# Three score banks, one bank for the chunk work with its places stretched, and V products two slots behind

## What was changed

Scores go round three banks (`score_bank(at)` is `score[at % 3]`), and a score waits for the exponential of three half tiles before, not two. `aux` becomes one bank: the statistics, the spread factors, queries, keys, the rest and V of a chunk pass through it one after another, over slots 4 to 30 of the chunk's span instead of 4 to 26. The product with V comes two slots behind the scores. GpSimd's copy of V moves from slot 4 of a head to slot 2, its normalisation for a fold goes 3 slots on, and folds, two chunks and the preparation of weights move to other slots. The same values are computed.

```diff
...
 LEAD = PER_SPAN + 1
-CHUNK_SLOT = (178, 202, 234, 266, 298, 330, 362, 394)
+CHUNK_SLOT = (180, 207, 234, 266, 298, 330, 362, 394)
 BEGIN = {CHUNKS * u + c: LAYER_SLOTS * (u - 1) + CHUNK_SLOT[c]
          for u in range(LAYERS) for c in range(CHUNKS) if CHUNKS * u + c >= LEAD}
+BEGIN.update({3: 6, 4: 42, 5: 69, 6: 109})
 CHUNK_SPAN = 32
-VALUE_SLOTS = (6, 7)
+VALUE_SLOTS = (5, 7)
 STATS_AT = 4
+SPREAD_AT = 12
+QK_AT = (14, 15, 16, 18, 19, 20)
+REST_AT = 22
+V_AT = (28, 29, 25, 26)
+TAKE_AT = (30, 27)
+SCALE_AT = (17, 21, 24)
+SPLIT_AT = (18, 22, 25)
+RESIDUE_AT = (19, 23, 26)
+STORE_AT = (21, 24, 28)
...
 FOLD_SPANS = (2, 2, 3, 4)
-FOLD_SLOT = (165, 177, 229, 293)
-LOAD_SLOT = (142, 170, 206, 270)
+FOLD_SLOT = (169, 186, 240, 304)
+LAST_THIRD = 229
+LOAD_SLOT = (142, 173, 206, 270)
+NORM_SLOT = (147, 175, 211, 275)
 HIGH = max(FOLD_HIGH)
...
-WEIGHT_SLOTS = (38, 40, 42, 44, 70, 72, 74, 76)
+WEIGHT_SLOTS = (37, 39, 41, 43, 100, 102, 104, 106)
 GAIN_SLOT = 8
-SCALE_SLOTS = (46, 81)
-BIAS_SLOTS = (78, 79, 80)
-BIAS_STORES = (84, 85, 86)
-LATE_SLOTS = range(88, 98)
+SCALE_SLOTS = (45, 111)
+BIAS_SLOTS = (108, 109, 110)
+BIAS_STORES = (112, 113, 114)
+LATE_SLOTS = range(116, 126)
 UNITS_SLOT = SLOTS - 150
...
 def begun(fold):
+    if fold == LAYERS * SPLIT - 2:
+        return LAYER_SLOTS * (LAYERS - 1) + LAST_THIRD
     return LAYER_SLOTS * (fold // SPLIT) + FOLD_SLOT[fold % SPLIT]
...
             return ctx.enter_context(nc.psum_tensor(name, [P, BANK], F32))
-        score = [bank("score0"), bank("score1")]
+        score = [bank("score0"), bank("score1"), bank("score2")]
         two = ctx.enter_context(nc.psum_tensor("two", [P, 3, BANK], F32))
...
         misc = two[:, 2, :]
-        aux = [bank("aux0"), bank("aux1")]
+        aux = bank("aux")
...
         def pair(g):
-            return score if g < LEAD and g % 2 else aux
+            if g >= LEAD:
+                return aux, aux
+            return (score[0], score[1]) if g % 2 else (aux, score[2])
+        def value_bank(g, j):
+            if g < LEAD - 1:
+                return pair(g)[j // 2], j % 2 * E
+            return aux, j % 2 * E
...
-            return score[i % 2][:, :] if u == 0 else aux[0][:, :]
-        obank = [misc, aux[0]]
+            return score[i % 2][:, :] if u == 0 else aux[:, :]
+        obank = [misc, aux]
         gbank = [score[0][:, :], score[1][:, :]]
+        def score_bank(at):
+            return score[at % 3]
...
                 for g, q in active(slot):
-                    if q in (17, 21, 24):
-                        store_part(g, (17, 21, 24).index(q))
+                    if q in STORE_AT:
+                        store_part(g, STORE_AT.index(q))
                 if slot == CONV_SLOT - 8:
...
-            def stats(g, bank):
+            def stats(g, bank, folded=0):
...
                 else:
-                    need(pe, vt_used, 2 * g)
+                    pe.wait_ge(vt_used, 2 * g)
+                    need(pe, new_ready, folded)
+                    if g == LEAD + 1:
+                        pe.wait_ge(wprep_out, 4)
+                        pe.wait_ge(scale_step, 8 * (LAYERS - 1) - 5)
+                    if g == LEAD + 3:
+                        pe.wait_ge(bes_out, LAYERS)
+                        pe.wait_ge(scale_step, 8 * LAYERS - 5)
                 for i in range(2):
...
-            def qkv(g, t, i, folded, spread_in_aux=True):
+            def qkv(g, t, i):
...
                         pe.wait_ge(image_low, 3 * (g + 1))
-                        if g == LEAD + 1:
-                            pe.wait_ge(wprep_out, 4)
-                            pe.wait_ge(scale_step, 8 * (LAYERS - 1) - 5)
-                        if g == LEAD + 2:
-                            pe.wait_ge(bes_out, LAYERS)
-                            pe.wait_ge(scale_step, 8 * LAYERS - 5)
-                        need(pe, vt_used, 2 * (g - (1 if g < LEAD else 0)))
-                        need(pe, new_ready, folded)
-                    if t == 1 and spread_in_aux:
-                        pe.wait_ge(rstd_done, g + 1)
+                        if g < LEAD:
+                            need(pe, vt_used, 2 * (g - 1))
+                        else:
+                            pe.wait_ge(rstd_done, g + 1)
+                    elif g >= LEAD:
+                        pe.wait_ge(qn_ready, 3 * g + 1)
                 w = wc[g // CHUNKS]
...
-                if j % 2 == 0:
-                    pe.wait_ge(qn_ready, 3 * g + (3 if j == 0 else 2))
+                if g < LEAD - 1:
+                    if j % 2 == 0:
+                        pe.wait_ge(qn_ready, 3 * g + (3 if j == 0 else 2))
+                elif j == 0:
+                    pe.wait_ge(vt_used, 2 * g + 1)
+                elif j == 2:
+                    pe.wait_ge(qn_ready, 3 * g + 3)
                 w = wc[g // CHUNKS]
-                o = (j % 2) * E
+                bank, o = value_bank(g, j)
                 for a, b in PRODUCTS:
                     rows = slice(0, PART_ROWS[a])
-                    last = mm(pair(g)[j // 2][:, o:o + E], x_split[rows, g % 2, b, j * P:(j + 1) * P],
+                    last = mm(bank[:, o:o + E], x_split[rows, g % 2, b, j * P:(j + 1) * P],
                               w[rows, a, 0:E], start=(a + b == 0), stop=(b == PARTS - 1))
...
-            def fold(p, part, projected):
+            def fold(p, part, projected, started=0):
...
                     pe.wait_ge(vt_used, 2 * projected)
+                    if started > projected:
+                        pe.wait_ge(pre_step, 13 * projected + 1)
                     need(pe, new_ready, p)
...
-                need(pe, exp_done, 2 * (KT * n + i) + half - 1)
+                at = 2 * (KT * n + i) + half
+                need(pe, exp_done, at - 2)
                 low, b = place(n)
...
                 for j in range(4):
-                    last = mm(score[half][32 * j:32 * j + 32, :], K6[rows, b, i * P + 32 * j:i * P + 32 * j + 32],
+                    last = mm(score_bank(at)[32 * j:32 * j + 32, :], K6[rows, b, i * P + 32 * j:i * P + 32 * j + 32],
                               Q6[rows, b, half * BANK:(half + 1) * BANK], start=True, stop=True)
...
             pe.wait_ge(setup_pool, SETUP)
+            pe.wait_ge(qn_ready, 3 * (LEAD - 1) + 2)
...
                         p1(n + AHEAD, i, half)
-                if slot:
-                    pv(*divmod(slot - 1, KT))
+                if slot > 1:
+                    pv(*divmod(slot - 2, KT))
                 if n < STEPS - 1 and i == TURN:
...
                     if 0 <= slot - begun(p) < 4:
-                        before = sum(at + 25 < begun(p) for at in BEGIN.values()) + LEAD
-                        fold(p, slot - begun(p), before)
+                        before = sum(at + TAKE_AT[0] < begun(p) for at in BEGIN.values()) + LEAD
+                        started = sum(at + STATS_AT < begun(p) for at in BEGIN.values()) + LEAD
+                        fold(p, slot - begun(p), before, started)
                 for g, q in active(slot):
                     if q == STATS_AT:
-                        stats(g, aux[1])
+                        stats(g, aux, folds_before(slot))
                 if slot in VALUE_SLOTS:
...
                 for g, q in active(slot):
-                    if q == 12:
-                        spread_rstd(g, aux[1][:, :])
-                    if q in (9, 10, 11, 14, 15, 16):
-                        m = (9, 10, 11, 14, 15, 16).index(q)
-                        qkv(g, m // 3, m % 3, folds_before(slot))
-                    if q == 18:
+                    if q == SPREAD_AT:
+                        spread_rstd(g, aux, folds_before(slot))
+                    if q in QK_AT:
+                        qkv(g, *divmod(QK_AT.index(q), 3))
+                    if q == REST_AT:
                         qkv_rest(g)
                         turn_rstd(g)
-                    if q in (21, 22, 24, 25):
-                        j = (24, 25, 21, 22).index(q)
-                        v_tokens(g, j)
+                    if q in V_AT:
+                        v_tokens(g, V_AT.index(q))
                 if slot in WEIGHT_SLOTS:
...
                     spread_den(n - 1)
-            pv(STEPS - 1, KT - 1)
+            for i in (KT - 2, KT - 1):
+                pv(STEPS - 1, i)
             spread_den(STEPS - 1)
...
                         image_high_part(g, q - 2)
-                    if q == 12:
-                        take_rstd(g, aux[1][:, :])
-                    if q in (14, 18, 21):
-                        high_part(g, (14, 18, 21).index(q))
-                    if q == 19:
+                    if q == SPREAD_AT + 1:
+                        take_rstd(g, aux[:, :])
+                    if q == REST_AT + 1:
                         take_rtok(g)
-                    if q in (23, 26):
-                        take_v(g, (26 - q) // 3)
+                    if q in SPLIT_AT:
+                        high_part(g, SPLIT_AT.index(q))
```

(44 more changed lines are left out.)

## The program it belongs to

```python
for wr, br, wqkv, we, be in layers:            # three
    cols = unfold(t)                           # D = 32*9 = 288 rows, 4096 tokens
    xr = wr @ layernorm(cols) + br             # E = 144
    q, k, v = split(wqkv @ xr)                 # 8 heads of 18
    # 4 spans of 1024 tokens, each attends to itself
    attn = softmax(einsum('bhsnd,bhsmd->bhsnm', q, k) * SCALE)
    o = einsum('bhsnm,bhsmd->bhsnd', attn, v)
    t = fold(we @ o + be + cols)               # 3 x 3 overlap-add, next layer's image
x = x + t0 + elu(conv3x3(t) + b)               # t0: the normalised x
```

## Where the time went without the edit

| what | value |
|---|---|
| time, median of 3 runs | 1705.57 us (1705.17 to 1710.01) |
| the profiled execution | 1707.58 us, span of its slowest core 1705.8 us |
| TensorE matmul busy | 1481.8 us, 87% of the span |
| VectorE busy | 1266.0 us, 74% |
| ScalarE busy | 1152.2 us, 68% |
| GpSimd busy | 335.3 us, 20% |
| exponentials (1536, mean 685 ns) | 972.7 us |
| maxima (1536, mean 683 ns) | 1005.1 us |
| products with V, first and last start | 106.2 and 1572.1 us |

### Profiler output for the unedited kernel

The page is one execution under the profiler, slowest core; times in us unless marked ns, Lnnn a source line. Parts: engine busy times, 40 slices in busy tenths (PEclk is TensorE's granted clock), DMA queues, the critical chain, the costliest instruction groups (busy, mean ns, idle before and its releaser), DMA issues.

```text
span 1705.8 us, 55706 instructions; the slowest of 8 cores (1686.0 to 1705.8 us)
## 1 busy us (share of the span) xinstructions
PE 1481.8 (87%) x23466; PEld 596.3 (35%) x23466; DVE 1266.0 (74%) x2567; ACT 1152.2 (68%) x2037; POOL 335.3 (20%) x380
## 2 busy tenths in 40 slices
PE   3799999998898998999989889989999988978399
PEld 1523333333333333333333333323333333222166
DVE  4688878887587787788887686877888875964243
ACT  2247777886686786788887677777788865957110
POOL 3301201221312221220130331032022232210000
PEclk9779999999899999999999999999999999989689
DMA  4220112122313122121132131131111242114220
GB/s 113 79 68 27 45 49 92 48 85 67 97 52 89 49 67 91 35 63 53 35 106 82 54 108 55 50 92 51 51 32 54 57 111 85 53 46 92 56 57 5
DMA packets 89212, 110.95 MB, mean 65 GB/s; under 512 B 35810, under 2 KB 61018, under 8 KB 88833
## 3 DMA queue, kind: packets, MB, share of 16 engines
q1 hardware_dynamic: 87233, 106.99, 21.9%
q10 hardware_dynamic: 1728, 0.39, 0.1%
HBM read 80.77 MB, written 25.97 MB: 63 GB/s over the span
## 4 chain that ended last, share of the span: by engine, by line
PE 48%; ACT 14%; issue 9%; DVE 9%; DMA 9%; SPq 6%; POOL 4%; ACTq 0%; POOLq 0%; DVEq 0%
PE score L1025 12%; ACT Pt L1275 12%; PE wsum L1036 12%; PE aux L959 5%; DVE mxs L1574 5%; PE aux L982 5%; DMA tq<-t_pad 5%; PE aux L1003 4%; PE score L1191 3%; POOL OPc L1835 3%; PE two L1015 2%; SPq L660 1%; SPq L666 1%; ACT late_img L1313 1%; PE aux L969 1%
## 5 line engine op out<-in xcount | busy, mean ns | idle before, releaser
L1574 DVE TENSOR_REDUCE mxs<-two 128x1 f32<-128x512 f32 x1536 | 1005.1, 683 | 285.3 <-PE two L1015 280.2
L1275 ACT ACTIVATE Pt<-score,escale 128x512 f32<-128x512 f32 x1536 | 972.7, 685 | 341.9 <-PE score L1025 334.6
L1025 PE MATMUL score<-Q,K 56*32 56x512 f16 x6144 | 554.4, 391 | 78.7 <-ACT Pt L1275 52.8
L1015 PE MATMUL two<-K,Q 54*32 54x512 f16 x6144 | 561.4, 395 | 17.7 <-DVE mxs L1574 17.5
L1036 PE MATMUL wsum<-Pt,Vh 128*32 128x256 f32 x6144 | 501.0, 398 | 41.6 <-POOL Vh L1817 38.7
L1025 PEld LDWEIGHTS score<-Q,K 56*32 56x32 f16 x6144 | 130.5, 89 | 474.9 <-ACT Pt L1275 371.2
L1036 PEld LDWEIGHTS wsum<-Pt,Vh 128*32 128x32 f32 x6144 | 122.3, 108 | 286.3 <-issue 240.6
L1015 PEld LDWEIGHTS two<-K,Q 54*32 54x32 f16 x6144 | 129.5, 89 | 52.4 <-DVE mxs L1574 51.1
L1817 POOL COPY Vh<-Vall 128x144 f32<-128x144 f32 x96 | 29.8, 316 | 590.9 <-PE wsum L1036 562.9
L959 PE MATMUL aux<-x_split,w_split 128*128 128x512 f32 (+1 forms) x322 | 120.1, 474 | 0.0
L1835 POOL TENSOR_TENSOR OPc<-OPc,Rb 120x396 f32<-120x396 f32 (+2 forms) x66 | 67.5, 1064 | 166.0 <-DMA tq<-t_pad 166.0
(11 more groups left out here) (194 smaller groups left out, 966.8 us busy)
## 6 DMA issues: line engine op xcount, KB each, us to landing
qkp<-parts SPq DMA_DIRECT2D x48, 256.0 KB, 2.2
o_pad<-On SPq DMA_DIRECT2D x384, 20.6 KB
blocks<-t_pad SPq DMA_DIRECT2D x112, 65.8 KB, 2.3
blocks<-t_pad SPq DMA_DIRECT2D x56, 131.5 KB, 2.8
Q<-qkp SPq DMA_DIRECT2D x96, 72.0 KB
K<-qkp SPq DMA_DIRECT2D x96, 72.0 KB
Rb<-rden_pad SPq DMA_DIRECT2D x36, 185.6 KB
blocks<-t_pad SPq DMA_DIRECT2D x28, 197.2 KB, 2.9
```

What stands on the lines that cost most here:

```text
L1015: last = mm(ring_bank(at)[32 * j:32 * j + 32, :], Q6[rows, b, i * P + 32 * j:i * P + 32 * j + 32], K6[rows, b, half * BANK:(half + 1) * BA ...
L1025: last = mm(score[half][32 * j:32 * j + 32, :], K6[rows, b, i * P + 32 * j:i * P + 32 * j + 32], Q6[rows, b, half * BANK:(half + 1) * BANK ...
L1275: act.activation(Pt[:, i % 4, half * BANK:(half + 1) * BANK], score[half][:, :], ACT.Exp, scale=escale[:, n // (SPLIT * HEADS):n // (SPLIT ...
L1574: dve.tensor_reduce(mxs[:, n % 2, half, i:i + 1], ring_bank(ring(n, e)), AX_X, ALU.max).then_inc(max_done, 1)
```

## Timing with the edit

The edit saved 3.4% of the run time.

The changed kernel takes 1648.78 us (median of 5 runs) against 1705.57 us: the ratio is 0.9659, 95% interval 0.9635 to 0.9683, so 3.4% or about 57 us less. Its profiled execution spans 1644.9 us on the slowest core.

A forecast was written before the change was run, and what follows sets the result against it. It took TensorE, busy 54.3 of 60 us in attention, as tightest. Copy 34, folds 11 and bank 25 made 70 us, less 12 of cost, plus 7 for the clock: 1706 - 65 = 1641 us, range 1603 to 1685.

The forecast's parts named there:

- The copy, forecast at 34 of 38.7 us: GpSimd's copy of V, put ahead of three of four normalisations per layer and read a slot later, saves 34 of 38.7 us.
- The clock, forecast at 7 us more: From 920 to 980 us: steadier matmuls hold the granted clock nearer 1.00 than 0.94, for 7 us.
- The later folds, forecast at 11 of 13.6 us: TensorE's waits for the normalised fold input: folds 4 to 11 slots later save 11 of 13.6 us.
- what was forecast as 4 us: Chunk at slot 180: the later folds squeeze it behind the fold loads, costing 4 us.
- The third score bank, forecast at 25 of 52.8 us: Attention slots: TensorE runs half a slot further ahead of ScalarE, saving 25 of 52.8 us of waits for exponentials.
- some returns as waits for the maxima: VectorE, nearly as full with its own ring of three, returns part of the 52.8 us, leaving 25 gained.
- The cost, forecast at 12 us: One chunk bank at 0.4 us for each of 21 chunks, 8 us, plus 4 us at slot 180 from later folds.
- The strongest rival: Single chunk bank: TensorE stands 21 x 4 x 1.5 = 126 us against 105 gained, near 1727 us; chance of slower 0.06.
- The V product two slots behind: Attention slots: reading V a slot later was counted within the copy's 34 of 38.7 us, with no separate size.

## Review

### Why the prediction was right, and where it was not

**Main cause.** The 57 us come for the most part from one thing: GpSimd's copy of V for the next head no longer stands behind its normalisation of a fold, which waits for DMAs. That part alone, put on the kernel before, took 1655.5 us, ratio 0.9692 (0.9665 to 0.9719), 53 us less, and removed the waits for the copy (38.7 us in 8 waits). Taken back from the changed kernel it cost 2.4%, about 40 us, and 44.6 us of those waits came back. The copy two slots earlier with the normalisations left in place gave 1707.3 us, ratio 0.9986: so it is the order on GpSimd, not the lead. The Trainium skill, "Perfetto Trace Analysis", Tensor Engine Instruction, calls GpSimd strictly first in, first out; the trace agrees, with two copies made one after the other (0.56 us) only after a 13.90 us wait and the 6.35 us of normalising that followed it.

**The copy, forecast at 34 of 38.7 us of waits:** right, 35.8 us. **The clock, forecast at 7 us more:** the forecast was of the whole change, and there the time at half clock fell only from 95.8 to 88.9 us, which is worth at most 3.5 us (an estimate: at half clock half of the time is lost). The copy order alone took it to 38.0 us, and that kernel got 53 us faster, about 14 more than the waits themselves. The rest of the change brought the half clock back: 21 us of it in slots 0 to 142 and 16 us in slots 165 to 210 and 421 to 466, where the two stands of the next paragraph lie.

**The later folds, forecast at 11 of 13.6 us:** the waits for the normalised fold input did vanish. But the same places brought what was forecast as 4 us: at the first chunk of the second and third layer ScalarE stands for a DMA and TensorE and VectorE behind it, 12.2 and 12.0 us on TensorE, and the clock drops to 0.50. Against the kernel before, with the waits it had there, slots 165 to 210 are 6.1 and slots 421 to 466 are 5.5 us longer: 12 us in all.

**The third score bank, forecast at 25 of 52.8 us:** too small, since the 52.8 us of matmul waits were not its ceiling. With two banks again the changed kernel was 2.0% slower, about 32 us, and the waits of the scores' weight loads for the exponentials rose from 190.8 to 387.6 us. That some returns as waits for the maxima was right: the matmuls' waits for them rose from 17.5 to 39.2 us. Another part returns where nothing was forecast: at the head's end the V product waits 21.1 us (1.4 before) until ScalarE has emptied the sum bank.

**The cost, forecast at 12 us for passing each chunk through one bank and for the later folds, is the step that failed.** The changed kernel with two score banks differs from the kernel before with the copy order alone in just the rest of the change: the chunk work in one bank with its stretched places, the later folds, the moved weight work and the later V product. The ratios are 0.9848 and 0.9692, so the rest costs 1.6%, about 27 us, uncertain by some 6. That is net: the fold waits (16.9 us in the second of these kernels) are gone in the first, so what was given for them is nearer 44 us, an estimate. Of it, 7 us lie in slots 165 to 210 and 7 in slots 421 to 466, where the two stands are, and 5 to 6 us each in slots 0 to 142, 210 to 421 and 512 to 654. Which of the parts takes them was not separated. The handovers as such are short: matmuls wait 2.3 us in all for ScalarE's read of a V piece and 2.5 us for its read of the spread factors, and the weight loads wait 13.0 us in 21 waits for the V piece, none over 1.1 us:

```profile
PE aux L987 <- ACT rstd L1285: 2.5, 14, 0.2
PE aux L1015 <- ACT Vall L1304: 2.3, 4, 0.6
```

```profile
PEld aux L1015 <- ACT Vall L1304: 13.0, 21, 1.1
```

The strongest rival, four handovers of 1.5 us in each of 21 chunks, did not happen.

**The V product two slots behind** was counted only as slack for the copy. Put one behind again, with ScalarE's emptying of the sum bank a slot earlier too, it cost 0.8%, about 13 us. The matmuls' waits do not show where; the weight loads' waits for the exponentials rose from 229.8 to 277.2 us.

So that the total came near, 1641 us for a measured 1648.8, is partly luck, since errors offset. The copy order with its clock was forecast at 34 + 7 = 41 us and gives 53 alone; the bank was forecast at 25 and gives 32; the rest was forecast at 11 - 12 = -1 us and gives -27. On top of the new copy order the bank and all the rest together bring 0.9692 - 0.9659 = 0.3%, some 6 us, and the intervals of the two ratios (0.9635 to 0.9683, 0.9665 to 0.9719) overlap, so even these are not clear. Without the new order they bring more: the changed kernel with the copy order put back has a ratio of 0.9895 (0.9867 to 0.9923), about 18 us.

### What to carry to other kernels

On an engine that runs a list in order, find what waits for a DMA and put work that the tightest engine needs ahead of it; a swap of two entries was worth 3.1% here, on an engine 20% busy. Count a long stand of TensorE, here 4.5 to 12 us, with the slow clock that follows. Ask of a wait that the profile leaves without a name what finished just before it ended. When a change gives one buffer and takes another, test the parts alone: the buffer that looked like the point of the change, worth 32 us, was nearly cancelled by the 27 us that the rest of the change cost.

### What the runs showed of the hardware

- A stand of TensorE of 4.54 us was followed by about 4 us at a granted clock of 0.50, in which eight matmuls of the V product took 1.08 us instead of 0.64. Eight such waits, 38.7 us, went with 58 us of half clock.
- Less time at half clock did not mean a faster kernel: that with two score banks had less of it (67.2 us) than the changed one (88.9 us) and was still 2.0% slower. The changed kernel in and after its 12 us stand, when for some of the half clock there was nothing to do:

```profile
452.00:456.00 4.00, 0.00 (x0) 0.00 (x0) 0.00 (x0) 0.00 (x0) 2.58 (x3) 0.72 0.13 44
456.00:460.00 4.00, 0.00 (x0) 0.00 (x0) 0.00 (x0) 0.00 (x0) 4.00 (x6) 0.50 0.63 182
460.00:464.00 4.00, 1.59 (x20) 0.44 (x24) 0.93 (x2) 3.32 (x7) 2.59 (x3) 0.50 0.23 75
```

- The clock also fell without a stand. On the profiled core of the changed kernel it was at 0.50 for 20.5 us from 310.4 us, while matmuls are shown busy all the time; before it, matmul waits from 296 us on were at most 0.8 us, and from 310.0 to 311.9 us 56 matmuls of one column run. The other seven cores show less than 7 us of half clock there. No run tests why:

```profile
306.00:310.00 4.00, 3.09 (x52) 0.86 (x50) 2.89 (x6) 3.12 (x7) 2.35 (x3) 1.00 0.04 11
310.00:314.00 4.00, 4.00 (x89) 2.33 (x96) 2.64 (x7) 1.27 (x2) 0.37 (x1) 0.55 0.23 72
314.00:318.00 4.00, 4.00 (x36) 1.05 (x28) 1.43 (x3) 1.27 (x2) 0.00 (x0) 0.50 0.00 1
```

- An image load issued 5.7 us earlier, behind the same fold loads, could be read only 0.6 us earlier, and a stand of 12.2 us was still 11.7 us.
